# A gate's affine step moved from ScalarE to GpSimd for three more chunks, and waits named in another order

**Profile.** The page is one execution under the profiler, slowest core; times in us unless marked ns, Lnnn a source line. Parts: engine busy times, 40 slices in busy tenths (PEclk is TensorE's granted clock), DMA queues, the critical chain, the costliest instruction groups (busy, mean ns, idle before and its releaser), DMA issues. The chain is left out here.

```text
span 333.5 us, 5241 instructions
## 1 busy us (share of the span) xinstructions
PE 273.6 (82%) x1672; PEld 209.1 (63%) x1672; DVE 242.5 (73%) x419; ACT 265.9 (80%) x513; POOL 226.8 (68%) x229
## 2 busy tenths in 40 slices
PE   6997599849998678889789798879869679967694
PEld 5655446628665567766455787657558567747573
DVE  2522647826655579895378999999899999996166
ACT  3148998999999999999999799999893899421230
POOL 2092356936769527999956489999927998937712
PEclk9599679978999779999999799999999999999989
DMA  7406003030303030303030202112300307000001
GB/s 215 128 4 251 9 0 128 12 123 0 128 1 128 0 126 3 134 0 109 20 126 2 101 27 87 49 28 100 128 0 1 129 0 191 0 0 3 21 11 31
DMA packets 8910, 21.26 MB, mean 64 GB/s; under 512 B 1258, under 2 KB 6356, under 8 KB 6836
## 3 DMA queue, kind: packets, MB, share of 16 engines
q1 hardware_dynamic: 8180, 20.07, 16.8%
q10 hardware_dynamic: 704, 0.87, 0.9%
HBM read 19.63 MB, written 1.31 MB: 63 GB/s over the span
## 5 line engine op out<-in xcount | busy, mean ns | idle before, releaser
L483 POOL TENSOR_TENSOR hC<-hst,crep 128x1024 f32<-128x1024 f32 x61 | 148.0, 2434 | 57.0 <-DVE hst L865 38.8
L639 ACT ACTIVATE bxT<-uT,bT 128x256 f32<-128x256 f32 x240 | 102.1, 498 | 0.0
L865 DVE TENSOR_TENSOR_SCAN hst<-dA,bx 128x512 f32<-128x512 f32 x64 | 74.8, 1208 | 33.5 <-PE bx L895 23.5
L895 PE MATMUL bx<-ident,bxT 128*128 128x128 f32 x512 | 72.9, 284 | 20.9 <-ACT bxT L639 13.2
L865 DVE TENSOR_TENSOR_SCAN hst<-dA,carry,bx 128x512 f32<-128x512 f32 x64 | 77.5, 1261 | 15.8 <-PE bx L895 8.9
L651 ACT ACTIVATE dA<-delta,aneg 128x512 f32<-128x512 f32 x128 | 85.0, 713 | 0.1
L895 PEld LDWEIGHTS bx<-ident,bxT 128*128 128x128 f32 x512 | 59.6, 146 | 39.4 <-ACT bxT L639 20.8
L1070 PE MATMUL yT<-ident,hC 128*128 128x128 f32 x512 | 69.8, 282 | 3.1 <-ACT ysb L604 3.1
L1070 PEld LDWEIGHTS yT<-ident,hC 128*128 128x128 f32 x512 | 61.0, 147 | 10.2 <-issue 8.4
L500 ACT ACT_TABLE_LOAD x27 | 34.6, 1283 | 4.2 <-issue 2.9
L997 PE MATMUL side<-xT,wkg 128*128 128x512 f32 (+1 forms) x62 | 28.2, 564 | 4.5 <-DVE xt L839 2.4
(11 more groups left out here) (151 smaller groups left out, 326.2 us busy)
## 6 DMA issues: line engine op xcount, KB each, us to landing
crep<-bc_scr SPq DMA_DIRECT2D x16, 1024.0 KB, 4.6
xt<-in_L_attn_a_x_dram SPq DMA_DIRECT2D x4, 256.0 KB, 4.9
out_dram<-xt SPq DMA_DIRECT2D x3, 256.0 KB, 6.3
crep<-in_L_attn_a_conv_w_dram ACTq DMA_DIRECT2D x1, 512.0 KB
wkg<-in_L_attn_b_W_ugg_dram SPq DMA_DIRECT2D x1, 384.0 KB, 4.0
win<-_L_attn_a_in_proj_w_dram ACTq DMA_DIRECT2D x1, 256.0 KB, 3.3
out_dram<-xt SPq DMA_DIRECT2D x2, 128.0 KB, 1.8
bc_scr<-pj SPq DMA_DIRECT2D x3, 64.0 KB, 4.2
```

The lines of the kernel that those rows point to most:

```text
L483: nc.gpsimd.tensor_tensor(hC[:, s % N_HC], hst[:, s % N_H], crep[:, q % N_CREP, s % PER_CREP, :].unsqueeze(1).broadcast_to([128, H, CT]), ...
L639: last = nc.scalar.activation(bxT[:, t % N_BXT, j, :], uT[:, par, j, :], ACT.Copy, scale=bT[:, par, j, n:n + 1])
L865: nc.vector.tensor_tensor_scan(out=hst[:, s % N_H, h, :], data0=dA[:, s % N_DA, h, :], data1=src, initial=0.0 if first else carry[:, n, h: ...
L895: last = nc.tensor.transpose(bank[:, j * 128:(j + 1) * 128], src[:, j, :], ident[:, :])
```

**Starting point.**

| | us |
|---|---|
| time, median of 3 | 333.18 |
| the profiled execution's own time | 335.31 |
| its span | 333.5 |
| ScalarE busy, 100 to 190 | 89.4 of 90 |
| VectorE busy, 100 to 160 | 43.9 of 60 |
| VectorE busy, 190 to 220 | 29.27 of 30 |
| VectorE busy, 220 to 250 | 28.72 of 30 |
| VectorE busy, 250 to 280 | 29.86 of 30 |
| GpSimd busy, 190 to 280 | 77.0 of 90 |
| VectorE idle before its 128 scans (L865) | 49.3 |

**Reference program.**

```python
x = x + _L0_attn_a_ref(_layernorm(x), ...)   # selective state-space scan: 16 states, 2 x 1024 tokens
x = x + _L0_ffn_ref(_layernorm(x), weight)   # x @ sign(weight).T
x = x + _L0_attn_b_ref(_layernorm(x), ...)   # gated recurrence, below
x = x + _L0_ffn_ref(_layernorm(x), weight)

# _L0_attn_b_ref
K = jax.nn.sigmoid(xn @ W_K)
u, g_in, g_out = jnp.split(xn @ W_ugg, 3, axis=-1)
u = u * jax.nn.sigmoid(g_in) * (1.0 - K)
Kshift = jnp.concatenate([jnp.zeros_like(K[:, :1]), K[:, :-1]], axis=1)
_, outputs = jax.lax.associative_scan(_combine, (Kshift, u), axis=1)
y = outputs * jax.nn.sigmoid(g_out) @ W_out
```

**Change tried.** GpSimd makes `kb` for every chunk, at the places `tk0` and `tk1` of its list; ScalarE's copy is gone, and ScalarE waits for the `kb` of the chunk before ahead of writing `tk` again. Beside that, at four places waits that stand in front of one instruction change their order.

```diff
@@ gpsimd, stage2
-                    if f"tk{h}" in now and c == NCH - 1:
+                    if f"tk{h}" in now:
                         pool.wait_ge(s_tk[h], p + 1)
-                        pool.wait_ge(s_kc, c)
+                        if c:
+                            pool.wait_ge(s_kc, c)
                         nc.gpsimd.tensor_scalar(kb[:, h, 1 + t0:1 + t1], tk[:, h, t0:t1], 0.5, 0.5, ALU.mult,
                                                 ALU.add).then_inc(s_k[h], 1)
@@ scalar, stage1 (sx)
+                        act.wait_ge(s_xcp[h], p + 1)
                         if p == 0 and h == 0:
                             act.wait_ge(s_bias, 1)
                             act.wait_ge(s_vec, 1)
-                        act.wait_ge(s_xcp[h], p + 1)
@@ scalar, stage2 (gate)
-                            if name == "k" and c < NCH - 1:
-                                act.wait_ge(s_tk[h], p + 1)
-                                nc.scalar.activation(kb[:, h, 1 + t0:1 + t1], tk[:, h, t0:t1], ACT.Copy, scale=0.5,
-                                                     bias=0.5).then_inc(s_k[h], 1)
@@ scalar, stage2
                 if "tk0" in now and c:
                     act.wait_ge(s_kc, c)
+                    for h in range(H):
+                        act.wait_ge(s_k[h], c)
@@ vector, stage1 (u)
+                    for h in range(H - 1, -1, -1):
+                        dve.wait_ge(s_delta[h], p + 1)
                     for h in range(H):
                         dve.wait_ge(s_xc[h], p + 1)
-                    for h in range(H):
-                        dve.wait_ge(s_delta[h], p + 1)
@@ vector, stage2 (w, v)
+                        dve.wait_ge(s_up[h], p + 1)
                         dve.wait_ge(s_tgi[h], p + 1)
-                        dve.wait_ge(s_up[h], p + 1)
...
+                        dve.wait_ge(s_w1[h], p + 1)
                         dve.wait_ge(s_tk[h], p + 1)
                         if h == 0:
                             dve.wait_ge(s_kz, 1)
-                        dve.wait_ge(s_w1[h], p + 1)
@@ vector, step
+                t = 2 * s + h
+                dve.wait_ge(bx_ready, t + 1)
+                dve.wait_ge(dA_done, t + 1)
                 if h == 0 and n == 0 and not first:
                     dve.wait_ge(carried, NS * (c // HPB + 1))
                 if h == 0 and s >= N_H:
                     multiplied(dve, s - N_H)
-                dve.wait_ge(dA_done, 2 * s + h + 1)
-                t = 2 * s + h
-                dve.wait_ge(bx_ready, t + 1)
```

**Forecast.** ScalarE was taken to bound the kernel to about 183 us, then VectorE, and after 290 us a chain of short steps. Stalls of 11 us, less 1.3 and 2.5, gave 340.3 us, 8 times in 10 between 335.0 and 344.5.

**After the run.** Run time went up by 2.4%.

| | before | after |
|---|---|---|
| time, us, median of 4 runs each | 333.88 (331.34 to 335.42) | 342.0 (338.63 to 349.09) |
| ratio, 95% interval | | 1.0242 (1.0176 to 1.0308) |
| the profiled execution's own time, us | 335.31 | 338.63 |
| its span, us | 333.5 | 335.8 |
| VectorE busy in it, us | 242.5 | 242.3 |

What follows compares the result with a forecast made beforehand.

Steps and rivals of the forecast that it cites:

- The stalls: VectorE waiting for GpSimd's `kb` before the second recurrence: about 5, 4 and 2 us in three chunks, 11 us added.
- `kb` was priced at 0.8 us: Each of six instructions added on GpSimd takes about 0.8 us, twice the half-sized one of the last chunk.
- The first of the two: First chunk, where ScalarE was taken as the limit: its two removed copies give back 1.3 us.
- The second term: VectorE idle time (2.2 us from 190 to 280) that a stall lets other engines fill: 2.5 us taken off.
- The order of the waits: Scans waiting long for TensorE lie mostly where ScalarE sets the pace, so reordered waits cost nothing.
- the return: Taken off the stalls: 1.3 us for ScalarE's copies and 2.5 us for VectorE idle time.

Runs made afterwards that it cites:

- the stall of the first chunk alone: The changed kernel with ScalarE's `kb` copy back in the second and third chunk, GpSimd making `kb` for first and last: 336.82 us, 1.0075 of before.

**Why the prediction was right in direction and size, and where its terms were off.**

**The main cause.** The time went from 333.9 to 342.0 us because GpSimd takes up `kb`, the coefficient that VectorE's second recurrence reads, only behind long instructions of its own list, and VectorE, which has next to no idle time behind that point, stands still for it: 5.0, 3.1 and 1.3 us in front of the second recurrence of the three chunks, 9.4 us in sum. With GpSimd's ten `kb` instructions left as they are, but put a few half steps earlier in its list, the stalls are gone and the kernel took 334.1 us, 1.0038 of before (0.9998 to 1.0079). With the changed order of the waits undone and `kb` alone moved it took 343.3 us. So it is the place, not the work and not the waits.

GpSimd ran its list in order: in the first chunk the tanh that `kb` needs was done at 168.3 us, and `kb` began at 177.6, behind the multiplication by C of the scan step that VectorE had just ended. The Trainium skill, "TensorE: Matmul & The Clock Gate", section "Architectural detail: the array is 16× 32×32, not 1× 128×128", says of GpSimd that each of its cores is strictly first in, first out; the trace agrees, by those 9.3 us.

**The stalls.** The prediction put them at 5, 4 and 2 us from the ends of GpSimd's multiplications by C and, for the third chunk, of its four base steps (its work on `xt`) in the trace before. The first measured 5.0 us. The second was over-sized: the prediction took the multiplication's 3.25 us from the trace before, where VectorE worked beside it; with VectorE standing still it took 2.35 us, and the stall was 3.1. The third was over-sized for a like reason, 1.3 us measured: the four base steps took 5.65 us in the trace before, where they began beside a multiplication of VectorE, and 3.62 after, because the first half's `kb` now stood ahead of them and took part of that delay (1.59 us instead of 0.62). `kb` was priced at 0.8 us and took 0.6 alone.

**What is given back.** The prediction took off 1.3 us for the first chunk's two copies, on the ground that ScalarE was the limit there, and 2.5 us for idle time of VectorE that a stall fills. The first of the two is the step that failed: up to the first stall the copies gave back nothing. With `kb` alone moved, VectorE began the last two scans ahead of the recurrence 0.38 us earlier than in the kernel before (175.67 against 176.05), and that is the lead it had at 166.29 (against 166.67), before ScalarE came to the place of the copies. ScalarE's share of 99% was taken as proof that it alone set the pace. But from 172.90 to 179.50 us before, around the copies, VectorE was busy 6.52 of 6.60 us, just as ScalarE was, and TensorE 6.43: with several engines busy nearly all of a stretch, a saving on one of them need not shorten it. With `kb` earlier in GpSimd's list the saving is seen as idle time: ScalarE was busy 28.2 instead of 29.7 us from 160 to 190 us, it waited 0.15 and 0.53 us for TensorE's products in the copies' place, and the kernel, without a stall, was not faster than before. That this equal time is made of no gain and no cost is not shown, as GpSimd's `kb` may cost a little there too: VectorE's second recurrence took 1.60 us beside GpSimd's work, against 1.25 before.

The second term was over-sized, and not where the prediction looked for it, in 190 to 280 us, where it counted 2.2 us of idle time: it lies right behind the first stall. With `kb` alone moved, the delay of VectorE against the kernel before fell from 4.6 us at the first recurrence to 3.1 us at the end of that chunk's second pair of recurrence and product, by 1.5 us, because the scan behind it no longer waits 1.1 us for TensorE, and because the product behind that takes 0.66 instead of 1.38 us, with GpSimd's multiplication no longer beside it; the recurrence itself took 0.35 us longer. In the 60 us from there to the next recurrence nothing more came back, where VectorE had been busy 29.3 of 30 us from 190 to 220 and 28.7 from 220 to 250. With the stall of the first chunk alone the kernel took 336.8 us, a loss of 1.1 to 3.9 us for a stall of 5.0.

**What was not foreseen.** A stall of VectorE also left TensorE without work, since its next transposes wait for a scan to free the buffer that they write: 4.07 us at the first stall after.

```profile
181.07 0.72 PEld L894 LDWEIGHTS bx<-ident,bxT 128*128 128x128 f32 x4 [4.07 <-DVE hst L864]
```

In the kernel with `kb` alone moved the granted clock was 0.82 in the 4.5 us behind the first stall and 0.57 in the next 6, against 0.72 in the corresponding stretch before (184 to 190 us). The busy times of the two stretches, with the clock as the third number from the end:

```profile
183.00:187.50 4.50, 1.02 (x4) 0.62 (x4) 4.46 (x6) 4.50 (x11) 0.42 (x1) 0.82 0.00 0
187.50:193.50 6.00, 5.13 (x28) 5.17 (x28) 5.63 (x12) 1.63 (x5) 2.36 (x1) 0.57 0.13 42
```

In the trace after, behind the second stall, 16 products with `wout` took 3.75 us at a granted clock of 0.50, the lower of its two levels (1.2 and 2.4 GHz), after 2.05 us without work; with `kb` alone moved 16 such products took 1.95 us in the drain, the last stretch, which has no scans, at a clock of 1.00:

```profile
247.21 3.75 PE L907 MATMUL side<-wout,tgo 128*128 128x128 f32 x16 [2.05 <-DVE tgo L817]
```

What this costs is small where VectorE has other work: with `kb` alone moved, its delay grew by 0.4 us from the end of the first chunk's pair to the sum that follows (3.08 to 3.47), and by 0.25 us behind the second chunk's (6.02 to 6.27). In the drain, where each step waits for the one before, it grew by 0.8 us, from 7.4 to 8.2. That the clock is the reason for these small growths is read from the traces and was not tried by itself.

**The order of the waits** was put at nothing, and alone it measured 0.999 of before (0.995 to 1.0031).

So the direction and the mechanism of the stalls stood, and the time came out close, 340.3 us predicted (the terms add up to 340.4) against 342.0. That it came so close is in part luck: the stalls were put at 11 us and measured 9.4, the return was put at 3.8 us and measured about 1.3 (9.4 less the 8.1 us of the ratio, -0.9 to 3.5 by its interval), and the two errors cancel. With `kb` alone moved hardly anything came back by the times: a loss of 10.6 us (9.1 to 12.2) for 9.3 us of stalls.

**What to carry to other kernels.**

Before moving work to an engine with idle time, look at what stands ahead of it in that engine's list at the moment when its result is wanted: the price is the time until that instruction ends, with its own waits, and not only that of the work moved. If the input is ready early, give the moved work an earlier place of its own; here that was worth 8 us. And where several engines are busy nearly all of a stretch, as ScalarE, VectorE and TensorE were here around the copies, none of them alone sets its length: take a small saving on one as zero until a run shows it.

**What the runs showed of the hardware.**

GpSimd and VectorE slowed each other in several pairs of instructions that read on-chip memory at the same time. In the trace after, `kb` of 128x512 took 0.62 us with VectorE at rest and 1.59 us while VectorE multiplied scan and C (2.94 us) beside it; the recurrence on VectorE took 1.55 us when it began with a `kb` still running beside it, and 1.20 us in the trace before. The Trainium skill, "SBUF — State Buffer", section "Who interferes with whom", says that a VectorE instruction with two inputs in SBUF contends with a GpSimd instruction that reads SBUF, and that the pair of ports they share is an exclusive lock. The trace agrees: the 1.59 us `kb` starts at 290.04 and ends at 291.63, 0.48 us behind the multiplication's end at 291.15, where a `kb` alone takes 0.62; and the recurrence starts at 178.29, while the second `kb` runs to 178.78, and is longer by 0.35 us.
